# Side products of a convolution stage as three f32r matmuls a branch

## What was changed

The side products are made as the tiles are: three f32r matmuls a branch, from the edge columns of `y_high` and `y_low` in place, with the side matrices in a high and a low tile of 128 weight columns a matrix. GpSimd copies the side matrices into the high tile (rounding), VectorE subtracts for the low one, once in two channels. The fp32 copy `d_side` of the side patches is gone.

```diff
@@ -34,7 +34,7 @@
 
 NROW, NSIDE, NTOP = 14 * P8, 4 * P8, 48
 SIDE = P8 + NSIDE
-WIDE = 68
+SLIDE = 120
 PIECE = 4
 PIECES = (NROW + NSIDE + NTOP) // PIECE
 CHUNK = 96
@@ -397,7 +397,7 @@
         m_tops = sb("m_top", [128, 2 * CHUNK + 1, NTOP])
         m_top = m_tops[:, 0:2 * CHUNK]
 
-        side_pad = sb("side_pad", [128, 2, P8 + 4 * (WIDE - P8)])
+        side_mat = [sb(f"side{k}", [128, 2, P8 + 4 * SLIDE], F32R) for k in ("_high", "_low")]
         mat = [sb(f"mat{k}", [128, 2, MAT], F32R) for k in ("_high", "_low")]
 
         shared = sb("shared", [128, B_RING * PIECE * 128])
@@ -405,21 +405,20 @@
         gt = shared[:, 0:G_RING * TILES].rearrange("p (n a) -> p n a", a=TILES)
         TOP_AT, SIDE_AT = G_RING * TILES, G_RING * TILES + TOPS * NM
         gt_top = shared[0:NTOP, TOP_AT:SIDE_AT].rearrange("p (t m) -> p t m", m=NM)
-        d_side = shared[:, SIDE_AT:SIDE_AT + SMALL_RING * 4 * NT].rearrange("p (n s b r) -> p n s b r", s=2, b=2, r=NT)
         clear = sem("clear_c")
         d_in = [sem(f"d_in{k}") for k in range(D_RING)]
         basis_in = [sem(f"basis_in{k}") for k in range(B_RING)]
         made_ps, made = sem("made_ps"), [sem("made_dve"), sem("made_act")]
         high_set, low_set = sem("high_set_c"), sem("low_set_c")
         mat_high, mat_low = sem("mat_high"), sem("mat_low")
-        side_in, small_in, top_done = sem("side_in"), sem("small_in"), sem("top_done")
-        side_set = sem("side_set")
+        small_in, top_done = sem("small_in"), sem("top_done")
+        side_high, side_low = sem("side_high"), sem("side_low")
         prod = [sem("prod_x1"), sem("prod_x2")]
         gelu_set, gated = sem("gelu_set"), sem("gated")
         top_gelu, top_gated = sem("top_gelu"), sem("top_gated")
         g_out = [sem(f"g_out{k}") for k in range(G_RING)]
         top_out = sem("top_out")
-        CLEARS = 4
+        CLEARS = 5
         block = ctx.enter_context(nc.Block())
 
 
@@ -438,6 +437,13 @@
 
         def split(y, slot):
             return y[:, slot].rearrange("p s (m r) -> p s m r", r=NT)
+
+        def own_side(p):
+
+            return view(m_side[:], 2 * (2 * p % CHUNK) * NSIDE, [[NSIDE, 4], [1, NSIDE]])
+
+        def apart(m, p):
+            return view(m[:, p % 2], P8, [[SLIDE, 4], [1, NSIDE]])
 
         def own_rows(p):
 
@@ -525,10 +531,13 @@
 
             def side(t, s):
 
-                out = ps[:, OUT[s] + t % O_RING, 0:TILES]
-                at = (2 * (t % 2) + s) * (WIDE - P8)
-                pe.matmul(view(out[0:WIDE], 0, [[(NJ - 1) * NT, 2], [1, NT]]), side_pad[:, t // 2 % 2, at:at + WIDE],
-                          d_side[:, t % SMALL_RING, s], start=False, stop=True, skip_group_check=True).then_inc(prod[s], 1)
+                out = view(ps[:, OUT[s] + t % O_RING], 0, [[(NJ - 1) * NT, 2], [1, NT]])
+                parts = (y_high[:, t % H_RING, s], y_low[:, t % L_RING, s])
+                at = (2 * (t % 2) + s) * SLIDE
+                for i, (mk, yk) in enumerate(PASSES):
+                    ins = pe.matmul(out, side_mat[mk][:, t // 2 % 2, at:at + 128], view(parts[yk], 0, [[(NM - 1) * NT, 2], [1, NT]]),
+                                    start=False, stop=(i == 2), skip_group_check=True)
+                ins.then_inc(prod[s], 1)
 
             def top(t, s):
                 at, slot = t % TOPS * NM, 2 * (t % CHUNK) + s
@@ -549,7 +558,7 @@
                 tiles(t, 0)
                 wait(pe, gated, t - O_RING + 1)
                 tiles(t, 1)
-                pe.wait_ge(side_set, t // 2 + 1)
+                pe.wait_ge(side_low, t // 2 + 1)
                 side(t, 0)
                 side(t, 1)
                 wait(pe, top_gated, t // TOPS)
@@ -605,6 +614,10 @@
             def matrices(p):
                 v.wait_ge(mat_high, p + 1)
                 v.tensor_tensor(padded(mat[1], p), own_rows(p), padded(mat[0], p).bitcast(F32), ALU.subtract).then_inc(mat_low, 1)
+
+            def side(p):
+                v.wait_ge(side_high, p + 1)
+                v.tensor_tensor(apart(side_mat[1], p), own_side(p), apart(side_mat[0], p).bitcast(F32), ALU.subtract).then_inc(side_low, 1)
 
             def gate(t):
                 v.wait_ge(prod[1], t + 1)
@@ -621,6 +634,8 @@
                     low(t)
                     matrices(t // 2)
                     low(t + 1)
+                if t % 2 == 0:
+                    side(t // 2)
                 if t % CHUNK + AHEAD < CHUNK:
                     low(t + AHEAD)
                 if t % 2 == 0 and (t + 2) % CHUNK:
@@ -631,7 +646,8 @@
         def _(pool):
             for k in range(2):
                 pool.memset(mat[k][:].bitcast(F32), 0.0).then_inc(clear, 1)
-            pool.memset(side_pad[:], 0.0).then_inc(clear, 1)
+            for k in range(2):
+                pool.memset(side_mat[k][:].bitcast(F32), 0.0).then_inc(clear, 1)
             pool.memset(m_tops[:, 2 * CHUNK], 0.0).then_inc(clear, 1)
             pool.wait_ge(clear, CLEARS)
             for t in range(HID):
@@ -641,15 +657,12 @@
                     pool.wait_ge(made[1], (t // CHUNK + 1) * PIECES // 2)
                 if t % 2 == 0:
                     wait(pool, prod[1], t - 2)
-                    at = 2 * (t % CHUNK)
-                    pool.tensor_copy(view(side_pad[:, t // 2 % 2], P8, [[WIDE - P8, 4], [1, NSIDE]]), m_side[:, at:at + 4]).then_inc(side_set, 1)
+                    pool.tensor_copy(apart(side_mat[0], t // 2), own_side(t // 2)).then_inc(side_high, 1)
                 pool.wait_ge(d_in[t % D_RING], 32 * (t // D_RING + 1))
                 wait(pool, top_done, t - SMALL_RING + 1)
                 own, k = d[:, t % D_RING], t % SMALL_RING
 
-                pool.tensor_copy(d_side[:, k], view(own, 0, [[NPATCH, 2], [(NM - 1) * NR, 2], [1, NT]])).then_inc(side_in, 1)
-
-                pool.wait_ge(side_in, t + 1)
+                pool.wait_ge(side_high, t // 2 + 1)
 
                 pool.tensor_copy(d_top[0:64, k], own[0:64, :, 0:NR * (NM - 1) + 1:NR])
                 first = lambda m: NR * m - 1
```

## The computation

```python
h = group_norm(x)                              # x: (4, 96, 256, 256) float32
h = einsum('oc,bchw->bohw', w_in, h)           # 96 -> 384 channels
h = irfft2(rfft2(8x8 patches of h) * fft_filt) # per channel
x12 = dwconv3x3(h, w_dw)                       # 384 channels
x1, x2 = x12[:, :192], x12[:, 192:]
x1 = relu(dwconv3x3(x1, w_dw3))
x2 = relu(dwconv5x5(x2, w_dw5))
x = x + einsum('oc,bchw->bohw', w_out, gelu(x1) * x2)
```

## Baseline

| what | value |
|---|---|
| time, median of 3 | 1188.95 us |
| profiled execution: its time / span of its slowest core | 1186.65 us / 1185.1 us |
| busy in the span: PE, PEld, DVE, ACT, POOL | 87%, 79%, 55%, 48%, 38% |
| first and last side matmul start | 388.1 us, 1000.9 us |
| 450 to 550 us: PE, DVE, ACT, POOL busy | 100.00, 72.22, 57.64, 83.56 us |
| 450 to 550 us: granted clock, DMA share | 1.00, 0.96 |
| side matmuls (L530), records, busy | 768, 72.6 us |
| GpSimd's copy of the side patches (L650), one at 621.14 us | 1.25 us |

### Profiler output for the unedited kernel

One profiled execution on the slowest core, in us unless ns is written; L12 is line 12 of the kernel. 1 busy time (PEld: TensorE's weight loads), 2 busy tenths in 40 slices (PEclk: granted clock), 3 DMA queues, 4 the chain that ended last, 5 costly groups with the idle time before them and its releaser, 6 DMA issues. The chain is left out here.

```text
span 1185.1 us, 25921 instructions; the slowest of 8 cores (1175.5 to 1185.1 us)
## 1 busy us (share of the span) xinstructions
PE 1035.3 (87%) x7744; PEld 933.2 (79%) x7744; DVE 649.0 (55%) x826; ACT 567.1 (48%) x778; POOL 448.7 (38%) x1064
## 2 busy tenths in 40 slices
PE   4585799996597999999999797999999998788877
PEld 4585699996497999999999797999999997222222
DVE  3376677664134577776776234677677775122222
ACT  3274466663233455555555132555555553433332
POOL 0000000000101788888887002888888885000000
PEclk9698799999699999999999898999999999798998
DMA  9994499999763999999999564999999994999997
GB/s 236 250 275 127 142 336 345 338 326 326 178 173 117 226 247 258 247 236 273 253 252 249 152 175 119 242 253 248 250 255 257 253 248 126 296 325 319 302 312 226
DMA packets 130198, 289.42 MB, mean 244 GB/s; under 512 B 26709, under 2 KB 51882, under 8 KB 130048
## 3 DMA queue, kind: packets, MB, share of 16 engines
q1 hardware_dynamic: 122896, 262.79, 79.9%
q10 hardware_dynamic: 7168, 24.97, 7.0%
HBM read 194.70 MB, written 93.00 MB: 243 GB/s over the span
## 5 line engine op out<-in xcount | busy, mean ns | idle before, releaser
L522 PE MATMUL psC<-y_high,mat_high 128*128 128x256 f32 x1152 | 342.9, 298 | 10.6 <-POOL d_top L658 10.6
L522 PE MATMUL psC<-y_high,mat_low 128*128 128x256 f32 x1152 | 326.5, 283 | 0.0
L522 PE MATMUL psC<-y_low,mat_high 128*128 128x256 f32 x1152 | 326.1, 283 | 0.0
L603 DVE TENSOR_TENSOR y_low<-d,y_high 128x1024 fp32r<-128x1024 f32 x192 | 239.8, 1250 | 97.2 <-ACT y_high L565 97.0
L522 PEld LDWEIGHTS psC<-y_high,mat_high 128*128 128x128 f32 x1152 | 220.1, 191 | 11.2 <-issue 11.1
L522 PEld LDWEIGHTS psC<-y_high,mat_low 128*128 128x128 f32 x1152 | 219.9, 191 | 0.0
L522 PEld LDWEIGHTS psC<-y_low,mat_high 128*128 128x128 f32 x1152 | 219.1, 190 | 0.0
L565 ACT CAST y_high<-d 128x1024 fp32r<-128x1024 f32 x192 | 200.1, 1042 | 0.1
L577 ACT ACTIVATE shared<-psC 128x272 f32<-128x272 f32 x192 | 76.4, 398 | 240.6 <-PE psC L530 235.8
L716 PE MATMUL psD<-g,w_out 96*96 96x512 f32 x268 | 137.1, 666 | 42.7 <-ACT g L697 38.2
L510 PE MATMUL psC<-feat,shared 112*128 112x192 f32 x768 | 132.9, 337 | 31.7 <-DMA shared<-in_basis 31.6
(11 more groups left out here) (88 smaller groups left out, 1460.4 us busy)
## 6 DMA issues: line engine op xcount, KB each, us to landing
d<-y_d SPq DMA_DIRECT2D x384, 271.8 KB, 4.6
y_d<-y SPq DMA_DIRECT2D x64, 544.0 KB, 5.7
g<-g_d SPq DMA_DIRECT2D x33, 768.0 KB, 19.0
shared<-in_basis SPq DMA_DIRECT2D x96, 224.0 KB, 2.8
g_d<-shared SPq DMA_DIRECT2D x192, 104.0 KB
y_d<-y SPq DMA_DIRECT2D x64, 272.0 KB, 5.3
xp<-in_x_patches SPq DMA_DIRECT2D x17, 768.0 KB, 14.3
xr<-in_x_tiles SPq DMA_DIRECT2D x33, 384.0 KB, 16.0
```

Source lines behind the costliest of these rows:

```text
L522: pe.matmul(out[:, j * NT:(j + NJ - 1) * NT], mat[mk][:, t // 2 % 2, start:start + 128], parts[yk][:, q % 2 * (NJ - 1) * NT:(q % 2 + 1) * ...
L603: v.tensor_tensor(split(y_low, t % L_RING), own_patches(t), split(y_high, t % H_RING).bitcast(F32), ALU.subtract).then_inc(low_set, 1)
```

## A guess before measuring

The prediction took TensorE to bound the convolution: 81 to 94 us more for the side products' weight loads, less 4 us for GpSimd's dropped copy, gave 1266 to 1279 us. It predicted 1271 us, range 1235 to 1288 us.

## Measured

Slower: a run takes 5.0% more time than it did.

The kernel with the change takes 1245.65 us (median of 4 runs, 1244.02 to 1250.33), the kernel before 1189.97 us beside it (4 runs, 1187.25 to 1202.99): ratio 1.0501, 95% interval 1.0476 to 1.0526, so about 5% slower. The kernel before was timed again with each group of experiments, and each kernel stands beside the time of its own group. The ratios, and the medians of the experiments, are of undisturbed runs only, and a ratio is not just the quotient of the two times beside it (here 1.0468).

What follows compares the result with a forecast made beforehand.

Steps and rivals of the forecast that it cites:

- TensorE sets the time there: In the convolution over 192 channels, TensorE is busy for all of the 100 us looked at and bounds the time.
- the load, not the stream, paces a short matmul, in f32r as in fp32: In the side products, weight loads set the pace: 0.8 to 0.9 ns a column, about 107 ns for 128 f32r columns.
- the side term: Six f32r side matmuls a channel take 0.64 to 0.71 us in place of 0.22 us, adding 81 to 94 us.
- nothing else on TensorE moves: In the convolution, the forecast's sum held no change of TensorE's time besides the side products and the 4 us credit.
- The credit of 4 us for GpSimd's shorter chain: Losing GpSimd's side-patch copy, taken as its largest at 1.25 us, saves 4 us of TensorE's 10.6 us of waits.
- the other side: Cheap f32r loads: six side matmuls at about 30 ns each, POOL waits gone, about 1175 us; chance of faster 0.04.

## Looking back

### Why the prediction was right in direction and too high

The change makes the kernel about 5% slower (ratio 1.0501, 1245.65 us), and the main cause is the weight loads of the side products. TensorE is busy for all of the 100 us looked at in the convolution stage, and each of the six f32r side matmuls of a channel loads 128 weight columns for only 32 moving ones, at 112 ns each but for the first. The side products of a channel went from 212 to 586 ns, 71.8 us over 192 channels. With 68 weight columns and all else left, the changed kernel took 1200.38 us, 45 us less; with 128 columns in its two fp32 products, the old one took 1218.47 us (one run), 30.5 us more. Of the 374 ns a channel, the width makes 150 ns and the two loads more (six for four) make 224 ns.

- **That TensorE sets the time there** was right. It is busy for 100.00 of 100 us before and after, at a granted clock of 1.00, and the added TensorE time of a channel (301 ns) times 192 is 57.8 us, where the span grew by 57.4 us.
- **That the load, not the stream, paces a short matmul, in f32r as in fp32,** was right. It was argued from a difference between 68 and 96 weight columns in the kernel before, and the two changes of width show it. The steps measured are 62 ns for 68 columns and 112 ns for 128, in both types. The page "TensorE: Matmul & The Clock Gate" of the Trainium skill, section "LDWEIGHTS (loading the stationary operand)", states that a load takes its columns divided by 1.2, in ns; by it 68, 96 and 128 columns would be 56.7, 80 and 106.7 ns (estimates). The traces agree but for about 5 ns more each: 62, 85 and 112 ns.
- **The size of the side term** was the first miss. The forecast put the six matmuls at 640 to 710 ns in place of 220 ns, so 81 to 94 us in all; they take 586 ns, 71.8 us more than before. The step of 112 ns lay in the forecast's 107 to 118 ns, but it applies to five of the six: the first step is only about 28 ns in every kernel here (27 to 29 ns), presumably as loads run ahead while the last tile still streams (inferred, not tested). Likewise the 55 ns a record read before was the mean of one step of 28 ns and three of about 61 ns.
- **That nothing else on TensorE moves** was the second miss, of about the same weight. The 18 tile matmuls of a channel fell from 2225 to 2152 ns, late in a channel from 119 to 113 ns a step, which gives 14.0 us back. This is no merit of the new products. With only an unused gap of 5,824 bytes ahead of the tile matrices, the distance by which the bigger side tiles push them, the old kernel's tiles took 2139 ns and the kernel 1173.30 us, ratio 0.9884. With the gap behind the matrices it took 1185.93 us, ratio 1.0000. With GpSimd's copy put back the changed kernel kept its 2152 ns, so the copy's traffic isn't the cause. Nor is the lower DMA rate of the changed kernel (228 GB/s): with the gap it was 259 GB/s against 252 GB/s before, and the tiles were faster all the same. With its matrices at the same place, then, the old kernel is about 72 us faster than the changed one (1173.30 against 1245.65 us), close to the 71.8 us of the side products.
- **The credit of 4 us for GpSimd's shorter chain** was too large. TensorE's waits for the small copies, two in the stage, fell from 10.6 to 10.0 us; with the copy put back they were 11.2 us, so it is worth 1.2 us. The forecast took the copy of the side patches for GpSimd's largest, from one row of 1.25 us. That row was a rare one, a copy held up by VectorE's subtraction (12 of the 192 copies took over 0.6 us); over the stage these copies have a median of 0.24 us and a mean of 0.30 us, below three of the other four small copies.
- **The forecast of the other side** had a slip in its sum. Loads at no cost were put at about 1175 us; 8 us less for the sides and all 10.6 us of waits less give 1171 us. Nothing hangs on it, as the loads were not free.

71.8 us of side products, less 14.0 us of tiles: near 58 us in place of the forecast's 77 to 90 us. The sum itself, 1266 to 1279 us, lies 20 us and more above the measured time. The range, which reached down to 1235 us, held it, though neither miss had been seen: so far that was luck. What stays open is which property of the matrices' place counts. A gap of 64 bytes gave ratio 0.9932, about half, and its channels differ in a pattern that repeats every four channels, as the places of the weights do (2205, 2131, 2208 and 2208 ns for the tiles). The changed kernel with 68 columns had its matrices at the same place as with 128, and its tiles took 2175 ns instead of 2152. So the place isn't all that counts; how the loads and streams fall against each other in time may be the rest, but no run here separates the two.

### What to carry to other kernels

Price a matmul with a short stream by its weight load. With 32 moving columns the load decides here, 62 ns for 68 weight columns and 112 ns for 128, in fp32 and in f32r alike, so three f32r passes at full width cost more than two fp32 passes at about half of it. Read the price from one step to the next and not from a mean over a short row of matmuls: the first of such a row took 28 ns, and the long matmul behind the last one 203 ns. Cut the weights to the columns that hold something before raising the number of passes; even so, the two loads more kept the changed kernel at ratio 1.0107 with 68 columns. Where a change adds or resizes a tile, everything behind it moves: give the old kernel a gap of the same size as a control, before a difference of a per cent is put down to the change itself.

### What the runs showed of the hardware

- The place of a weight tile alone is worth 1.2% of this kernel: with an unused gap of 5,824 bytes ahead of the weights and nothing else changed, the tile steps went from 119 to 113 ns at the same granted clock (1.00). The page "TensorE: Matmul & The Clock Gate" of the Trainium skill, section "Step-by-step: what each phase is for", states that a load of the next weights takes no read bandwidth from the running matmul, as TensorE has two read ports. No run here says whether the load or the stream is held up, but with the two overlapping, the address of the weights does change the step, so the sentence can't be taken to mean that a load never costs the stream anything.
- At half the granted clock (0.50, so 1.2 GHz, from 384.5 to 388 us of the kernel before, after TensorE had waited 5.3 us) the place no longer shows: the tile steps of that first channel are 213 ns in the kernel before and in the one after. The steps that a weight load paces double as well: 114 ns for 68 columns (sides before), 160 ns for 96 (tops) and 213 ns for 128 (sides after), for 62, 85 and 112 ns at the full clock. The window of the kernel before (busy us of PE, PEld, DVE, ACT and POOL with the count of records, then clock, DMA share and GB/s):

```profile
384.50:388.00 3.50, 3.50 (x18) 3.50 (x18) 0.00 (x0) 0.00 (x0) 2.21 (x10) 0.50 0.76 193
```

- A GpSimd copy that falls beside VectorE's subtraction for `y_low` ends just after it, however small the copy is. The two rows, from the timelines of GpSimd and of VectorE in the kernel after (the copy ends at 642.01 us, the subtraction at 641.96 us):

```profile
640.75 1.26 POOL L671 COPY d_top<-d 64x2 f32<-64x2 f32 x1
```

```profile
640.73 1.23 DVE L612 TENSOR_TENSOR y_low<-d,y_high 128x1024 fp32r<-128x1024 f32 x1 [0.56 <-ACT y_high L574]
```

This copy takes 0.18 us where VectorE does nothing. Which copy is held up depends on which comes along then. In the kernel before it was mostly the copies of lines 656 and 654, and seldom the one of the side patches (line 650); in the kernel after it is the copy of line 671. The groups of both kernels:

```profile
L656 POOL COPY d_top<-d 64x32 f32<-64x32 f32 x192 | 142.0, 740 | 7.8
L654 POOL COPY d_top<-d 64x64 f32<-64x64 f32 x192 | 112.6, 587 | 25.5 <-POOL shared L650 1.2
L650 POOL COPY shared<-d 128x64 f32<-128x64 f32 x192 | 57.5, 299 | 31.9 <-POOL d_top L658 22.6 <-PE psC L535 8.6 <-issue 0.7
```

```profile
L671 POOL COPY d_top<-d 64x2 f32<-64x2 f32 x192 | 207.8, 1082 | 7.9
```

So GpSimd's busy time fell from 448.7 to 387.0 us, by about the 57.5 us of the copy that is gone, and the time spent held up by VectorE stayed and moved to another copy.
